# B and C of a selective scan: spread over 128 partitions by DMA through DRAM instead of by TensorE through PSUM

## What was changed

The steps `B` and `C` on TensorE, the selecting matrix and the bf16 split are gone. `low` is one copy of the projected rows out of PSUM. SyncE's DMA queue stores the 32 rows of B and C to DRAM (`rows`, once a batch), and in each round loads the two rows of B and the two of C back onto all 128 partitions (`bc`, two DMAs, into one of two buffers). `ub` and `hc` read them from SBUF. The PSUM bank of `xp` is free after `low`. The constants of `plan` are other ones, so the order of all strands is another. To make room, `a_neg` shares the tile of `m_a_log`, and `m_tmp` is one chunk smaller.

```diff
@@ -225,8 +225,9 @@
...
-    add(28.5, "xp", PE, 1.8, ["silu"], psum=(1, "r1"))
-    add(30.5, "low", DVE, 4.0, ["xp", Far("scan", ("C", NS // 2 - 1), 2)], ["dt_low", "hi", "bc1", "r1", "hi2", "bc2", "r2"])
+    add(28.5, "xp", PE, 1.8, ["silu"], psum=(1, "low"))
+    add(30.5, "low", DVE, 0.5, ["xp", Far("front", "rows", 1)])
+    add(31.5, "rows", SYNC, 0.6, ["low", Far("scan", ("bc", NS // 2 - 1), 2)])
     for q in range(2):
         add(32 + q, ("dt", q), PE, 0.9, ["low"], psum=(1, "soft"))
...
     for n in range(NS // 2):
         t = 9.7 * n
-        add(t - 2, ("B", n), PE, 0.3, [("sc", n - 1, 0) if n else Far("scan", ("sc", NS // 2 - 1, 1), 1), Far("front", "soft", 0)],
-            psum=(1, ("ub", n, 1)))
-        add(t + 2, ("C", n), PE, 0.3, [("ub", n, 0)], psum=(1, ("hc", n, 1)))
+        add(t - 12, ("bc", n), SYNC, 1.2, [Far("front", "rows", 0), ("hc", n - 2, 1) if n > 1 else Far("scan", ("hc", NS // 2 - 2 + n, 1), 1)])
...
         for i in range(2):
-            add(t + 1.25 * i, ("ub", n, i), DVE, 1.21,
-                [("B", n), Far("front", "dtu", 0)] + ([("acc", n - 1, i)] if n else [Far("scan", ("acc", NS // 2 - 1, i), 1), Far("setup", ("wqs", 1), 0)]))
+            add(t + 1.25 * i, ("ub", n, i), DVE, 1.3,
+                [("bc", n), Far("front", "dtu", 0)] + ([("acc", n - 1, i)] if n else [Far("scan", ("acc", NS // 2 - 1, i), 1), Far("setup", ("wqs", 1), 0)]))
             add(t + 2.5 + 2.35 * i, ("sc", n, i), DVE, 2.38, [("ub", n, i), ("dec", n, 2 * i + 1)])
-            add(t + 7.2 + 1.25 * i, ("hc", n, i), DVE, 1.21, [("sc", n, i), ("C", n)])
+            add(t + 7.2 + 1.25 * i, ("hc", n, i), DVE, 1.3, [("sc", n, i), ("bc", n)])
...
+EVEN, PERIOD = 0.0032, 201
 LEANS = {
-    "perceiver": Lean(387, {PE: 0.01, DVE: -0.27, SCALAR: -0.02, POOL: 2.92}),
-    "causal": Lean(228, {PE: -0.08, DVE: -0.05, SCALAR: 0.14, POOL: 10.67}),
-    "cross": Lean(150, {PE: -0.25, DVE: -0.02, SCALAR: -0.35, POOL: 4.82}),
-    "scan": Lean(-9, {PE: 0.07, DVE: 0.72, SCALAR: 0.8, POOL: 6.98}),
-    "front": Lean(-37, {PE: -1, DVE: -0.49, SCALAR: 6.0, POOL: 15.79}),
-    "keys": Lean(554, {PE: 20.92, DVE: -1, SCALAR: 2.28, POOL: 12.78}),
-    "setup": Lean(-204, {PE: 22.36, DVE: 0.25, SCALAR: 7.1, POOL: 14.51}),
-    "ahead": Lean(2790, {PE: 19.28, DVE: 50.06, SCALAR: 18.62, POOL: 40.33}),
+    "perceiver": Lean(425, {PE: -0.04, DVE: -0.18, SCALAR: 0.53, POOL: 2.14}),
+    "causal": Lean(202, {PE: 0.02, DVE: 0.1, SCALAR: 0.41, POOL: 11.87}),
+    "cross": Lean(172, {PE: -0.13, DVE: -0.42, SCALAR: 0.21, POOL: 6.79}),
+    "scan": Lean(-85, {PE: 3.49, DVE: 0.64, SCALAR: 0.88, POOL: 10.64}),
+    "front": Lean(37, {PE: 0.44, DVE: -0.45, SCALAR: 5.33, POOL: 30.57}),
+    "keys": Lean(294, {PE: 16.78, DVE: 0.78, SCALAR: 9.96, POOL: 0.12}),
+    "setup": Lean(-637, {PE: 67.6, DVE: 4.13, SCALAR: 3.2, POOL: 16.76}),
+    "ahead": Lean(2232, {PE: 16.84, DVE: 10.92, SCALAR: 4.49, POOL: 5.62}),
...
         key_weight_load = [loads(f"key_weight_load{i}") for i in range(2)]
+        bc_store = loads("bc_store")
+        bc_load = [loads(f"bc_load{i}") for i in range(2)]
...
-        m_tmp = sb(ph1, "m_tmp", [P, NI, T])[:]
-        dt_low = m_tmp[6 * NS:6 * NS + DR, 2, :]
-        bc_split = [sb(ph1, f"bc_split{i}", [6 * NS, T], BF16) for i in range(2)]
+        m_tmp = sb(ph1, "m_tmp", [P, ND + 1, T])[:]
+        low = m_tmp[0:6 * NS + DR, ND, :]
+        dt_low = m_tmp[6 * NS:6 * NS + DR, ND, :]
+        bc_rows = [sb(ph1, f"bc_rows{i}", [P, 2, 2 * T]) for i in range(2)]
...
-                bank, split = bank_of(R, b, "xp"), bc_split[b % 2]
-                rows_of, r, hi = bank[0:6 * NS, 0:T], m_tmp[0:6 * NS, 1, :], m_tmp[0:6 * NS, 0, :].bitcast(BF16)[:, 0:T]
                 g.wait_ge(*R.done(b, "xp"))
-                if b >= 2:
-                    g.wait_ge(*S.done(b - 2, ("C", NS // 2 - 1)))
-                e.tensor_copy(dt_low, bank[6 * NS:6 * NS + DR, 0:T]).then_inc(*R.inc(b, "dt_low"))
-                e.tensor_copy(hi, rows_of).then_inc(*R.inc(b, "hi"))
-                g.wait_ge(*R.done(b, "hi"))
-                e.tensor_copy(split[0:2 * NS, :], hi[0:2 * NS]).then_inc(*R.inc(b, "bc1"))
-                e.tensor_tensor(r, rows_of, hi, ALU.subtract).then_inc(*R.inc(b, "r1"))
-                g.wait_ge(*R.done(b, "r1"))
-                e.tensor_copy(hi, r).then_inc(*R.inc(b, "hi2"))
-                g.wait_ge(*R.done(b, "hi2"))
-                e.tensor_copy(split[2 * NS:4 * NS, :], hi[2 * NS:4 * NS]).then_inc(*R.inc(b, "bc2"))
-                e.tensor_tensor(r, r, hi, ALU.subtract).then_inc(*R.inc(b, "r2"))
-                g.wait_ge(*R.done(b, "r2"))
-                e.tensor_copy(split[4 * NS:6 * NS, :], r[4 * NS:6 * NS]).then_inc(*R.inc(b, s))
+                if b:
+                    g.wait_ge(*bc_store.at(b))
+                    g.wait_ge(*R.done(b - 1, ("dt", 1)))
+                e.tensor_copy(low, bank_of(R, b, "xp")[0:6 * NS + DR, 0:T]).then_inc(*R.inc(b, s))
...
+        def rows_loaded(b, n):
+            return bc_load[n % 2].at(2 * ((b * (NS // 2) + n) // 2 + 1))
+
+        def sync_front(e, g, b, s):
             g.wait_ge(*R.done(b, "low"))
-            g.wait_all(psum.free(S, b, s))
-            for i in range(2):
-                row = (0 if k == "B" else NS) + 2 * n + i
-                m = e.matmul(bank[:, i * T:(i + 1) * T], sel[:, row:row + 1].to_broadcast([6 * NS, P]), bc_split[b % 2][:], start=True, stop=True)
-            m.then_inc(*S.inc(b, s))
+            if b >= 2:
+                g.wait_ge(*rows_loaded(b - 2, NS // 2 - 2))
+                g.wait_ge(*rows_loaded(b - 2, NS // 2 - 1))
+            e.dma_start(bc_dram[b % 2].rearrange("w n (k t) -> (w n k) t", k=2), low[0:2 * NS, :]).then_inc(*bc_store.inc())
+
+        def sync_scan(e, g, b, s):
+            n = s[1]
+            g.wait_ge(*bc_store.at(b + 1))
+            if b or n >= 2:
+                g.wait_ge(*(S.done(b, ("hc", n - 2, 1)) if n >= 2 else S.done(b - 1, ("hc", NS // 2 - 2 + n, 1))))
+            for w in range(2):
+                e.dma_start(bc_rows[n % 2][:, w, :], bc_dram[b % 2, w, n].partition_broadcast(P)).then_inc(*bc_load[n % 2].inc())
 
         def vector_scan(e, g, b, s):
             k, n, i = s
-            each = lambda w: bank_of(S, b, (w, n)).rearrange("p (k t) -> p k t", k=2).unsqueeze(1).to_broadcast([P, 2, 2, T])
+            each = lambda w: bc_rows[n % 2][:, w, :].rearrange("p (k t) -> p k t", k=2).unsqueeze(1).to_broadcast([P, 2, 2, T])
             if k == "ub":
-                g.wait_ge(*S.done(b, ("B", n)))
+                g.wait_ge(*rows_loaded(b, n))
                 g.wait_ge(*R.done(b, "dtu"))
                 if b or n:
                     g.wait_ge(*(S.done(b, ("acc", n - 1, i)) if n else S.done(b - 1, ("acc", NS // 2 - 1, i))))
                 if b == 0:
                     g.wait_ge(*wq_store.at(2))
-                e.tensor_tensor(state[i], uT[b % 2][:, 2 * i:2 * i + 2, :].unsqueeze(2).to_broadcast([P, 2, 2, T]), each("B"), ALU.mult).then_inc(
+                e.tensor_tensor(state[i], uT[b % 2][:, 2 * i:2 * i + 2, :].unsqueeze(2).to_broadcast([P, 2, 2, T]), each(0), ALU.mult).then_inc(
                     *S.inc(b, s))
             elif k == "sc":
                 f, d = (a.rearrange("p c k t -> p (c k t)") for a in (state[i], decay[i][:]))
@@ -1000,9 +997,9 @@
                 g.wait_ge(*S.done(b, ("ub", n, i)))
                 e.tensor_tensor_scan(f, d, f, 0.0, ALU.mult, ALU.add).then_inc(*S.inc(b, s))
             elif k == "hc":
-                g.wait_ge(*S.done(b, ("C", n)))
+                g.wait_ge(*rows_loaded(b, n))
                 g.wait_ge(*S.done(b, ("sc", n, i)))
-                e.tensor_tensor(state[i], state[i], each("C"), ALU.mult).then_inc(*S.inc(b, s))
```

More of the change, by code:

```diff
@@ L554 @@
 Lean = namedtuple("Lean", "begin handicap")
-EVEN, PERIOD = 0.0046, 198
+EVEN, PERIOD = 0.0032, 201
 LEANS = {
-    "perceiver": Lean(387, {PE: 0.01, DVE: -0.27, SCALAR: -0.02, POOL: 2.92}),
-    "causal": Lean(228, {PE: -0.08, DVE: -0.05, SCALAR: 0.14, POOL: 10.67}),
-    "cross": Lean(150, {PE: -0.25, DVE: -0.02, SCALAR: -0.35, POOL: 4.82}),
-    "scan": Lean(-9, {PE: 0.07, DVE: 0.72, SCALAR: 0.8, POOL: 6.98}),
-    "front": Lean(-37, {PE: -1, DVE: -0.49, SCALAR: 6.0, POOL: 15.79}),
-    "keys": Lean(554, {PE: 20.92, DVE: -1, SCALAR: 2.28, POOL: 12.78}),
-    "setup": Lean(-204, {PE: 22.36, DVE: 0.25, SCALAR: 7.1, POOL: 14.51}),
-    "ahead": Lean(2790, {PE: 19.28, DVE: 50.06, SCALAR: 18.62, POOL: 40.33}),
+    "perceiver": Lean(425, {PE: -0.04, DVE: -0.18, SCALAR: 0.53, POOL: 2.14}),
[6 more added lines that the diff above has]
+    "ahead": Lean(2232, {PE: 16.84, DVE: 10.92, SCALAR: 4.49, POOL: 5.62}),
 }
@@ L616, in decoder_kernel @@
         SD = Marks(semaphore("constants_vector_done"), [
-            "ident0", "rne", "half", "causal0", "ones", "rows0", "heads0", "heads", "sel0", "sel", "pads", "bf"])
```

(23 more changed lines are left out.)

## What the kernel has to compute

```python
x_dbl = jnp.einsum('bld,ed->ble', u, W_x)
dt = x_dbl[..., :DT_RANK]
Bm = x_dbl[..., DT_RANK:DT_RANK + D_STATE]
Cm = x_dbl[..., DT_RANK + D_STATE:]
dt = jnp.einsum('blr,dr->bld', dt, W_dt)
dt = jax.nn.softplus(dt + b_dt)
A = -jnp.exp(A_log.astype(jnp.float32))
dA = jnp.exp(jnp.einsum('bld,dn->bldn', dt, A))
dBu = jnp.einsum('bld,bln->bldn', dt * u, Bm)
def step(hst, inp):
    dA_t, dBu_t, C_t = inp
    hst = dA_t * hst + dBu_t
    y_t = jnp.einsum('bdn,bn->bd', hst, C_t)
    return (hst, y_t)
```

## The kernel as it stood

| | before |
|---|---|
| median of 3 runs | 3658.48 us (3658.16 to 3662.25) |
| profiled execution | 3660.19 us, span 3658.4 us |
| TensorE (PE) busy | 3251.0 us, 89% of the span |
| PE weight loads | 2461.6 us, 67% |
| VectorE (DVE) busy | 2546.1 us, 70% |
| ScalarE (ACT) busy | 2251.8 us, 62% |
| GpSimd (POOL) busy | 1865.6 us, 51% |
| DMA | 253.42 MB, 69 GB/s on the mean |
| chain that ended last | PE 65%, DVE 12%, ACT 9%, POOL 9%, issue 4% |

### One profiled run, no edit

One profiled execution on the slowest core, in us unless ns is written; L12 is line 12 of the kernel. 1 busy time (PEld: TensorE's weight loads), 2 busy tenths in 40 slices (PEclk: granted clock), 3 DMA queues, 4 the chain that ended last, 5 costly groups with the idle time before them and its releaser, 6 DMA issues.

```text
span 3658.4 us, 54074 instructions
## 1 busy us (share of the span) xinstructions
PE 3251.0 (89%) x20076; PEld 2461.6 (67%) x20076; DVE 2546.1 (70%) x3650; ACT 2251.8 (62%) x5005; POOL 1865.6 (51%) x1928
## 2 busy tenths in 40 slices
PE   5888899989899999999999999998988989779879
PEld 4666677777677777777777777777776767554338
DVE  6887676777777777777777777777867643314885
ACT  4656666757575757676767675757575745335851
POOL 4447565656564656564747464656565542210221
PEclk8899999999999999999999999999999999989989
DMA  5432222121222222222222222222121222210002
GB/s 184 110 98 79 66 61 77 53 84 57 82 58 82 59 78 63 73 66 70 68 64 74 67 74 67 70 62 79 60 72 61 85 75 71 75 61 1 0 0 84
DMA packets 343469, 253.42 MB, mean 69 GB/s; under 512 B 32552, under 2 KB 334840, under 8 KB 338600
## 3 DMA queue, kind: packets, MB, share of 16 engines
q1 hardware_dynamic: 338760, 249.13, 22.8%
q10 hardware_dynamic: 4448, 0.84, 0.1%
HBM read 220.09 MB, written 29.80 MB: 68 GB/s over the span
## 4 chain that ended last, share of the span: by engine, by line
PE 65%; DVE 12%; ACT 9%; POOL 9%; issue 4%; DMA 1%; ACTq 0%; SPq 0%; POOLq 0%; DVEq 0%
PE banks L1045 9%; PE banks L1474 6%; PE banks L1142 5%; PE banks L1975 4%; PE banks L1505 4%; PE banks L1515 3%; PE banks L1120 3%; PE banks L858 3%; PE banks L1491 3%; PE banks L1477 3%; PE banks L1145 2%; PE banks L1158 2%; PE banks L1180 2%; PE banks L1984 2%; POOL a_attn L1405 2%
## 5 line engine op out<-in xcount | busy, mean ns | idle before, releaser
L1001 DVE TENSOR_TENSOR_SCAN states<-decay,states 128x1024 f32<-128x1024 f32 x256 | 605.7, 2371 | 30.1 <-ACT decay L1015 29.6
L1030 POOL TENSOR_TENSOR y_sum<-y_sum,states 128x512 f32<-128x512 f32 x256 | 325.9, 1273 | 350.7 <-DVE states L1005 347.2
L1612 POOL TENSOR_SCALAR x_attn<-x_attn,x_stat 128x333 f32<-128x333 f32 x512 | 280.9, 562 | 434.7 <-DVE x_stat L1549 434.7
L1015 ACT ACTIVATE decay<-dtT,a_neg 128x255 f32<-128x255 f32 x1024 | 442.5, 502 | 50.8 <-DVE states L1001 50.7
L995 DVE TENSOR_TENSOR states<-uT,banks 128x1024 f32<-128x1024 f32 x256 | 310.6, 1216 | 144.9 <-POOL y_sum L1032 132.1
L1405 POOL TENSOR_SCALAR a_attn<-a_attn,a_stat 128x128 f32<-128x128 f32 (+1 forms) x512 | 345.3, 692 | 65.1 <-DVE a_stat L1275 65.1
L1545 DVE TENSOR_REDUCE x_stat<-banks 128x2 f32<-128x666 f32 x256 | 216.7, 847 | 218.6 <-PE banks L1497 217.2
L1005 DVE TENSOR_TENSOR states<-states,banks 128x1024 f32<-128x1024 f32 x256 | 304.7, 1204 | 54.6 <-PE banks L982 54.6
L1032 POOL TENSOR_TENSOR y_sum<-y_sum,states 128x512 f32<-128x512 f32 x256 | 325.7, 1272 | 20.1
L1595 ACT ACTIVATE x_attn<-banks 128x768 f32<-128x768 f32 x256 | 207.1, 809 | 156.3 <-PE banks L1505 156.0
L1587 ACT ACTIVATE x_attn<-banks,x_stat 128x333 f32<-128x333 f32 x512 | 270.1, 539 | 3.8 <-DVE x_stat L1545 3.8
(11 more groups left out here) (258 smaller groups left out, 7440.4 us busy)
## 6 DMA issues: line engine op xcount, KB each, us to landing
cross_w<-w_ternary SPq DMA_DIRECT2D x32, 1024.0 KB, 4.8
x_weight<-p_wk SPq DMA_DIRECT2D x136, 128.0 KB, 2.5
x_weight<-p_wv SPq DMA_DIRECT2D x136, 128.0 KB, 2.4
a_weight<-a_wq_scaled SPq DMA_DIRECT2D x128, 128.0 KB, 2.5
a_weight<-a_wk SPq DMA_DIRECT2D x128, 128.0 KB, 2.5
a_weight<-a_wv SPq DMA_DIRECT2D x128, 128.0 KB, 2.4
x_weight<-p_wq_scaled SPq DMA_DIRECT2D x128, 128.0 KB, 2.5
wo<-a_wo SPq DMA_DIRECT2D x16, 1024.0 KB, 5.9
```

The costliest lines, as they stand in the source:

```text
L1001: e.tensor_tensor_scan(f, d, f, 0.0, ALU.mult, ALU.add).then_inc(*S.inc(b, s))
L1015: m = e.activation(decay[c // 2][:, c % 2, q, 1:T], dtT[b % 2][:, c, 1:T], ACT.Exp, scale=a_neg[:, c, 2 * n + q:2 * n + q + 1])
L1030: e.tensor_tensor(part_of, part_of, state[i][:, :, 0, :], ALU.add).then_inc(*S.inc(b, ("acc", n, i, 0)))
```

## Timing with the edit

The kernel now needs 4.9% more time.

The kernel after takes 3839.19 us (3829.64 to 3847.15, 4 runs) where the kernel before takes 3658.98 us (3658.16 to 3662.25, 4 runs) on the same chip: a ratio of 1.049, 95% interval 1.0477 to 1.0502. It is 180 us slower. The profiled execution has a span of 3845.3 us.

A forecast was written before the change was run, and what follows sets the result against it. TensorE was taken to bound the kernel; 60 to 95 us off it, plus a little from banks and shorter waits, less some the order gives back, made about 70 us: 3588 us, range 3530 to 3665.

The forecast's parts named there:

- TensorE bounds the kernel there and the chain runs from matmul to matmul: In a 1000 us stretch amid the batches, TensorE is busy 917 us, VectorE 745; waits run mostly from matmul to matmul.
- 60 to 95 us come off TensorE: Removing 512 matmuls on TensorE saves 95.8 us of busy time, or 59 us of chain for 256 pairs.
- The extra SBUF operand costs VectorE 3%, 18 us in all, and nobody else anything: VectorE's 512 multiplications, reading both operands from SBUF, go from 1204 to about 1240 ns each, 18 us more.
- VectorE's 54.6 us wait for the C matmuls goes, and the split of the projected rows (`low`) shrinks by 40 us: VectorE no longer waits 54.6 us for C matmuls; `low` goes from seven instructions of about 0.42 us to one.
- The DMA engines are no bound at 29%: 256 loads of 256 KB add about 67 MB to 253 MB; DMA engines go from 23% to some 29% busy.
- The way to the other side was a queue of SyncE that holds up the weights, or rows that come late: `bc` loads waiting for `hc` delay weights, or rows reach `ub` late: 100 us lost, about 3690 us; chance of slower 0.14.
- 3588 us, 70 us gained: Whole kernel: TensorE's 60 to 95 us, a little from banks and shorter waits, less what the order gives back.
- the two banks that are free: Rounds no longer hold two of eight PSUM banks; some of TensorE's 83 us idle in 1000 should go, unpriced separately.

## Afterwards

### Why the prediction was wrong

The main cause: the multiplications by B and C went from one SBUF input and one PSUM input to two SBUF inputs, and VectorE with two SBUF inputs and GpSimd shut each other out for whole instructions. With the multiplications of the kernel after replaced by reductions of the same length with one SBUF input, in the same order and with the same transfers, the time fell from 3839.19 to 3528.79 us. With the second operand of the kernel before read from a constant row in SBUF instead of PSUM and nothing else changed, it rose from 3662.14 to 3919.28 us. With that operand read from a constant row in PSUM instead of SBUF in the kernel after, planned with seven PSUM banks in both cases, it fell from 4004.07 to 3793.64 us. So the blocking is worth 310 us in one order, 257 in another and 210 in a third. It reaches the time through TensorE, which stood idle for 584 us of the span instead of 407, 177 of the 187 us by which the span grew; its waits for the scalings of x_attn and a_attn on GpSimd went from 54 to 287 us.

- **TensorE bounds the kernel there and the chain runs from matmul to matmul.** Right for the kernel before (chain 65% TensorE), not for the kernel after: 35% TensorE and 33% GpSimd. An engine that was busy for 51% of the span and made 9% of the chain became a third of what sets the end.
- **60 to 95 us come off TensorE.** Its busy time did not fall: 3251.0 us in the kernel before, 3261.4 in the kernel after, with 512 matmuls fewer. The work did, by an estimate: busy time times mean granted clock went from 3251.0 x 0.961 = 3124 us to 3261.4 x 0.933 = 3043 us, 81 us less. TensorE now stands for the scalings of x_attn on GpSimd (221.8 us of waiting, 13.7 in the kernel before), and at the lower clock its busy time makes up for what was removed. With the reductions of one input it is busy for 3172.3 us at a clock of 0.956, 79 us less than in the kernel before. So this term was about right; it did not reach the time.
- **The extra SBUF operand costs VectorE 3%, 18 us in all, and nobody else anything.** This is the step that failed. The 3% came from two additions that differ in one operand, 692 ns against 672, and such a pair shows only what the instruction takes when nothing stands in its way. Undisturbed, the multiplications take the old time (medians 1225 and 1215 ns, 1220 and 1206 in the kernel before); but on the mean they went from 1216 and 1204 ns to 1448 and 1324, and all of them together from 615 to 703 us, 88 us more where 18 had been allowed. The larger bill went to GpSimd, whose 1928 instructions took 498 us longer, and the sum had no term for GpSimd at all. The warning stood in the trace of the kernel before. A GpSimd operation on 128x2 elements took 688 ns at its shortest and 2612 at its longest; in one such case it starts at 1547.47 us and lasts 2.61 us, and a scan with two SBUF inputs runs from 1547.30 to 1549.59. Scans cost GpSimd some 247 us in that kernel already, and the change gave VectorE 512 more instructions of this kind.
- **VectorE's 54.6 us wait for the C matmuls goes, and the split of the projected rows (`low`) shrinks by 40 us.** The wait went to 0.0 us. `low` went from 43.0 to 6.6 us, 36 less; the working counted seven instructions of 0.42 us a batch, and the kernel before has eight, of 0.22 to 0.43 us. VectorE's busy time rose from 2546.1 to 2637.0 us all the same; with the reductions of one input it is 2519.5, so that term was right.
- **The DMA engines are no bound at 29%.** Right: 29.8% measured, and with the loads of B and C left out the kernel after took 3842.67 us instead of 3839.19, no difference that stands out of the noise.
- **The way to the other side was a queue of SyncE that holds up the weights, or rows that come late.** A wrong rival. SyncE does wait for the buffers of B and C (464.1 us in total, until the multiplication by C two rounds back is done), and TensorE waits 38.0 us for loads of the cross weights where it waited 4.0 in the kernel before. But both waits are there in the run with the reductions as well (401.7 and 35.6 us), which took 3528.79 us, and no multiplication waits for a load. Right direction, wrong mechanism, and too small: 3690 us. What these waits cost by themselves was not measured.
- **3588 us, 70 us gained.** What the change brings apart from the blocking is 131 us (3659.82 to 3528.79), more than forecast. How it divides between the matmuls that are gone, the two banks that are free and the other order was not separated: to put the matmuls back changes the list of steps and with it the order, and an order depends much on that (the kernel before, planned with the new constants, took 4408.95 us).

The Trainium skill's page "SBUF — State Buffer", in the section "Who interferes with whom", says that a VectorE instruction with at most one SBUF input, outside its two-port modes, does not contend with GpSimd. The runs agree: GpSimd's addition to y_sum took 1281 ns on the mean with the reductions of one SBUF input, against 1464 with the multiplications of two in the same order, and 1275 ns with one operand of the multiplications in PSUM, against 1462 with both in SBUF, in one order too.

### What to carry to other kernels

PSUM as the home of an operand is not only a detour through TensorE: here it also kept a multiplication on VectorE and the work of GpSimd from blocking each other, which was worth 210 to 310 us. Before an operand moves from PSUM to SBUF, list the VectorE instructions that then have two SBUF inputs, their length and count, and what GpSimd has to do at the same time; price the waiting of both, not the instruction alone. In a trace, the sign of it is an engine whose busy time grows with the same instruction count, and an instruction whose mean climbs while its shortest duration stays. The median stays too where fewer than half are caught, as with x_attn (546 and 547 ns); with the operation on 128x2 elements it rose from 700 to 1605 ns.

### What the runs showed of the hardware that had not been expected

- Waiting for the other engine is recorded as busy time: the same 1928 GpSimd instructions took 1865.6 us in the kernel before, 2363.4 in the kernel after, and 1888.3 in the latter with reductions of one input for the multiplications.
- It goes both ways within a few microseconds: a multiplication of 1.2 us took 2.21, then an addition of 1.27 us took 2.14.
- Where TensorE waited more, its granted clock was lower and its busy time longer. With the same 19564 matmuls it was busy for 3261.4 us at a mean clock of 0.933 in the kernel after, with 584 us idle, and for 3172.3 us at 0.956 with the reductions of one input, with 357 us idle. In the stretch from 1000 to 2000 us it was busy for 869 us at 0.95 in the kernel after, for 917 us at 0.97 in the kernel before.
- An operation on 128x2 elements on GpSimd can take longer than a scan on VectorE, 2371 ns on the mean: 2612 ns, against 688 at its shortest.
